# Delta-rule heads: the base inverse on GpSimd, narrow join tiles, ScalarE evictions, loops written out

### What is the reference?

```python
def step(S, inp):
    qt, kt, vt, gt, bt = inp
    S = S * gt[..., None]
    pred = jnp.einsum('bhk,bhkv->bhv', kt, S)
    delta = (vt - pred) * bt[..., None]
    S = S + kt[..., None] * delta[:, :, None, :]
    o = jnp.einsum('bhk,bhkv->bhv', qt, S)
    return (S, o)
...
q, k, v = (short_conv(hidden_states @ W, conv) for W, conv in ...)   # 4 taps, SiLU; q and k normalised
_, o = jax.lax.scan(step, S0, (q, k, v, g, beta))
normed = o * jax.lax.rsqrt(jnp.mean(o * o, -1, keepdims=True) + EPS) * norm_w
o = normed * jax.nn.sigmoid(g2)
return o.reshape(B, T, H * DV) @ Wo
```

### Which lines change?

- The 16x16 substitution moves from VectorE to GpSimd, is written on the transposed inverse, and is queued for head h+1 at the end of GpSimd's step h, behind that head's last key decays. Its blocks leave after the fifth pair level, in eight DMAs of the 16-row diagonal strips instead of one of the whole square.
- The joins move one pair level earlier. Level 16 is as before. Levels 32 and 64 multiply only the blocks that are not zero, with tiles of 32x32 and 64x64 on parts of the partitions, and ScalarE evicts both rounds of them.
- The last two pair levels (32 and 64) are evicted by ScalarE as plain copies of blocks, and VectorE only scales the queries there.
- The products with values and states follow one level earlier. The hardware loops over heads are written out on all engines, so that addresses and semaphore counts are constants.

```diff
--- before.py
+++ after.py
@@ -32,9 +32,9 @@
 NCH = N // C
 LEVELS = [1 << i for i in range(7)]
 BASE = 16
-JOINS = [bs for bs in LEVELS if bs >= BASE]
 NBLK = N // BASE
 DIAG = BASE * (C + 1)
+BL_OPS = 2 + 2 * (BASE - 2)
 HF = 4 * D
 GROUP = 64
 NWQ = KD * 2 * HF + (HF // P) * D
...
@@ -340,36 +341,39 @@
 
             def head(h):
                 sp.wait_ge(s["hp_mm"], h * 4)
-                sp.dma_start(w_head, io["w_head"][bass.ds(h, 1), :, :].rearrange("o p n -> p (o n)")
+                sp.dma_start(w_head, io["w_head"][h]
                              ).then_inc(s["head_in"], 16)
 
             def tail(h):
                 sp.wait_ge(s["wo_mm"], h * 2)
-                sp.dma_start(w_tail, io["w_tail"][bass.ds(h, 1), :, :].rearrange("o p n -> p (o n)")
+                sp.dma_start(w_tail, io["w_tail"][h]
                              ).then_inc(s["tail_in"], 16)
 
             def beta(h):
                 wait(sp, "b_kb", h)
                 wait(sp, "vb_done", h)
-                sp.dma_start(k_beta, beta_dram[bass.ds(h, 1), :].partition_broadcast(P)).then_inc(s["beta_in"], 16)
+                sp.dma_start(k_beta, beta_dram[h:h + 1, :].partition_broadcast(P)).then_inc(s["beta_in"], 16)
 
             def blocks_out(h, slot):
 
-                sp.wait_ge(s["p_ev"], h * 14 + 14)
-                sp.dma_start(square(2), k_nt2[slot][:, :, 0, :]).then_inc(s["nb_out"], 16)
-                sp.wait_ge(s["nb_out"], h * 16 + 16)
-                sp.dma_start(bl_nt[0:NBLK], on_diagonal(2)).then_inc(s["nb_in"], 16)
+                sp.wait_ge(s["p_ev"], h * 10 + 10)
+                for r in range(C // BASE):
+                    at = slice(r * BASE, (r + 1) * BASE)
+                    sp.dma_start(nb_dram.rearrange("(c r) j i -> r j c i", r=C // BASE)[r],
+                                 k_nt2[slot][at, :, 0, at]).then_inc(s["nb_out"], 16)
+                sp.wait_ge(s["nb_out"], h * 128 + 128)
+                sp.dma_start(bl_nt[0:NBLK], nb_dram).then_inc(s["nb_in"], 16)
 
             def blocks_back(h):
 
-                for q, src in enumerate((bl_x, bl_xt)):
-                    sp.wait_ge(s["bl_done"], h * 2 + q + 1)
+                for q, src in enumerate((bl_xt, bl_x)):
+                    sp.wait_ge(s["bl_done"], h * BL_OPS + BL_OPS - 1 + q)
                     sp.dma_start(on_diagonal(q), src[0:NBLK]).then_inc(s["xb_out"], 16)
-                wait(sp, "y_mm", h * 2 * len(JOINS))
+                wait(sp, "y_mm", h * 4)
                 wait(sp, "d1_mm", h)
                 sp.wait_ge(s["xb_out"], h * 32 + 32)
-                sp.dma_start(k_x, square(0)).then_inc(s["xu_in"], 16)
-                sp.dma_start(k_up, square(1)).then_inc(s["xu_in"], 16)
+                sp.dma_start(k_up, square(0)).then_inc(s["xu_in"], 16)
+                sp.dma_start(k_x, square(1)).then_inc(s["xu_in"], 16)
 
             beta(0)
             head(1)
...
@@ -747,42 +748,77 @@
             def key_transposes(h):
 
                 pe.wait_ge(s["fk_ev"], h * 14 + 14)
-                pe.wait_ge(s["p_ev"], h * 14 + 13)
+                pe.wait_ge(s["pa_ev"], h * 4 + 3)
                 for b in range(B):
                     mm = pe.transpose(ps[:, 4, b * C:(b + 1) * C], k_khat[:, 2 * b * C:(2 * b + 1) * C], ident[:])
                 mm.then_inc(s["kt_mm"], 1)
 
 
-            def inverse_y(h, slot, n):
+            def join16_y(h, slot):
+
                 for g in range(2):
-                    if n == 0:
+                    if g == 0:
                         wait(pe, "o_ev", h * 2)
-                        pe.wait_ge(s["p_ev"], h * 14 + (13 + g))
+                        pe.wait_ge(s["pa_ev"], h * 4 + 4)
                         pe.wait_ge(s["xu_in"], h * 32 + 32)
-                    else:
-                        pe.wait_ge(s["z_ev"], h * (2 * len(JOINS)) + (2 * (n - 1) + g + 1))
                     for c in range(4 * g, 4 * g + 4):
                         mm = pe.matmul(ps[:, g, (c % 4) * C:(c % 4 + 1) * C], k_nt2[slot][:, c, 0, :], k_x[:, c, :],
                                        start=True, stop=True)
                     mm.then_inc(s["y_mm"], 1)
 
-            def inverse_z(h, n):
-                bs = JOINS[n]
+            def join16_z(h):
                 for g in range(2):
-                    pe.wait_ge(s["y_ev"], h * (2 * len(JOINS)) + (2 * n + g + 1))
+                    pe.wait_ge(s["y_ev"], h * 2 + (g + 1))
                     for c in range(4 * g, 4 * g + 4):
                         at = (c % 4) * C // 2
-                        low = k_y[:, c, :].rearrange("p (n two s) -> p n two s", two=2, s=bs)[:, :, 0, :]
-                        upp = k_up[:, c, :].rearrange("p (n two s) -> p n two s", two=2, s=bs)[:, :, 1, :]
-                        if n < len(JOINS) - 1:
-                            pe.matmul(ps[:, 2 + g, at:at + C // 2], k_up[:, c, :], low, start=True, stop=True)
+                        low = k_y[:, c, :].rearrange("p (n two s) -> p n two s", two=2, s=16)[:, :, 0, :]
+                        upp = k_up[:, c, :].rearrange("p (n two s) -> p n two s", two=2, s=16)[:, :, 1, :]
+                        pe.matmul(ps[:, 2 + g, at:at + C // 2], k_up[:, c, :], low, start=True, stop=True)
                         mm = pe.matmul(ps[:, 2 + g, 256 + at:256 + at + C // 2], k_y[:, c, :], upp,
                                        start=True, stop=True)
                     mm.then_inc(s["z_mm"], 1)
 
+            def join32_y(h, slot):
+
+                pe.wait_ge(s["z_ev"], h * 2 + 2)
+                for c in range(NCH):
+                    for a in range(2):
+                        lo, up = slice(64 * a, 64 * a + 32), slice(64 * a + 32, 64 * a + 64)
+                        mm = pe.matmul(ps[up, a, c * 32:(c + 1) * 32], k_nt2[slot][lo, c, 0, up], k_x[lo, c, lo],
+                                       start=True, stop=True)
+                mm.then_inc(s["y_mm"], 1)
+
+            def join32_z(h):
+
+                pe.wait_ge(s["ja_ev"], h * 4 + 1)
+                for c in range(NCH):
+                    for a in range(2):
+                        lo, up = slice(64 * a, 64 * a + 32), slice(64 * a + 32, 64 * a + 64)
+                        pe.matmul(ps[up, 2 + a, c * 32:(c + 1) * 32], k_up[up, c, up], k_y[up, c, lo],
+                                  start=True, stop=True)
+                        mm = pe.matmul(ps[lo, 2 + a, c * 32:(c + 1) * 32], k_y[up, c, lo], k_up[up, c, up],
+                                       start=True, stop=True)
+                mm.then_inc(s["z_mm"], 1)
+
+            def join64_y(h, slot):
+
+                pe.wait_ge(s["ja_ev"], h * 4 + 2)
+                for c in range(NCH):
+                    mm = pe.matmul(ps[64:P, 0, c * 64:(c + 1) * 64], k_nt2[slot][0:64, c, 0, 64:C],
+                                   k_x[0:64, c, 0:64], start=True, stop=True)
+                mm.then_inc(s["y_mm"], 1)
+
+            def join64_z(h):
+
+                pe.wait_ge(s["ja_ev"], h * 4 + 3)
+                for c in range(NCH):
+                    mm = pe.matmul(ps[0:64, 2, c * 64:(c + 1) * 64], k_y[64:P, c, 0:64], k_up[64:P, c, 64:C],
+                                   start=True, stop=True)
+                mm.then_inc(s["z_mm"], 1)
+
             def first_values(h):
 
-                pe.wait_ge(s["z_ev"], (h + 1) * (2 * len(JOINS)))
+                pe.wait_ge(s["ja_ev"], h * 4 + 4)
                 pe.wait_ge(s["vt_sb"], h + 1)
                 for b in range(B):
                     mm = pe.matmul(ps[:, 0, b * C:(b + 1) * C], k_up[:, 2 * b, :], k_vt[:, 2 * b, :],
@@ -834,21 +870,29 @@
                 for n in range(len(LEVELS)):
                     more = chunks and n + 1 < len(LEVELS)
                     if inverse:
-                        if 2 <= n < 2 + len(JOINS):
-                            inverse_y(h, slot, n - 2)
+                        if n == 1:
+                            join16_y(h, slot)
+                        elif n == 2:
+                            join32_y(h, slot)
+                        elif n == 3:
+                            join64_y(h, slot)
+                        elif n == 4:
+                            first_values(h)
                         elif n == 5:
-                            first_values(h)
-                        elif n == 6:
                             predictions(h, slot)
                     if more:
                         pair_products(h + 1, 1 - slot, n + 1, 0)
                     next(side, None)
                     if inverse:
-                        if 2 <= n < 2 + len(JOINS):
-                            inverse_z(h, n - 2)
+                        if n == 1:
+                            join16_z(h)
+                        elif n == 2:
+                            join32_z(h)
+                        elif n == 3:
+                            join64_z(h)
+                        elif n == 4:
+                            states(h, slot)
                         elif n == 5:
```

(202 more changed lines are left out.)

### What did one profiled run look like?

One profiled execution on the slowest core, in us unless ns is written; L12 is line 12 of the kernel. 1 busy time (PEld: TensorE's weight loads), 2 busy tenths in 40 slices (PEclk: granted clock), 3 DMA queues, 4 the chain that ended last, 5 costly groups with the idle time before them and its releaser, 6 DMA issues.

```text
span 2554.9 us, 24004 instructions
## 1 busy us (share of the span) xinstructions
PE 1785.7 (70%) x8160; PEld 1190.3 (47%) x8160; DVE 1691.5 (66%) x2410; ACT 846.9 (33%) x941; POOL 415.6 (16%) x363
## 2 busy tenths in 40 slices
PE   3515656613399994467788887888877878767498
PEld 0101111213155552245666666666655766657347
DVE  6589999485111112368798888988888888874511
ACT  2322222112033330143454433444334544332330
POOL 0000000001600006222222222222222212221000
PEclk9858777856699997678899998999999999988797
DMA  6403333001255552101101111111111011111000
GB/s 228 134 17 115 115 114 115 35 0 57 103 158 174 178 156 87 49 23 44 37 28 39 43 39 46 24 43 38 34 46 40 28 38 34 39 31 32 3 0 17
DMA packets 167244, 164.91 MB, mean 65 GB/s; under 512 B 57560, under 2 KB 139032, under 8 KB 165616
## 3 DMA queue, kind: packets, MB, share of 16 engines
q1 hardware_dynamic: 162544, 151.28, 19.6%
q0 software_dynamic: 4608, 12.59, 1.5%
HBM read 119.47 MB, written 44.37 MB: 64 GB/s over the span
## 4 chain that ended last, share of the span: by engine, by line
PE 39%; DVE 23%; issue 7%; DMA 6%; POOL 4%; ACT 2%; SPq 0%; DVEq 0%; POOLq 0%; ACTq 0%
PE ps L524 5%; PE ps L743 5%; PE ps L765 5%; PE ps L611 4%; DVE arena L1587 4%; DMA arena<-diag_scratch 3%; DVE arena L1582 3%; PE ps L779 3%; PE ps L574 2%; DVE y_acc L1623 2%; PE ps L918 2%; PE ps L778 2%; PE ps L573 2%; DVE y_acc L1619 2%; POOL arena L1721 2%
## 5 line engine op out<-in xcount | busy, mean ns | idle before, releaser
L1747 POOL TENSOR_TENSOR arena<-arena 128x256 f32<-128x256 f32 x224 | 220.3, 987 | 908.0 <-PE ps L743 907.7
L743 PE MATMUL ps<-arena 128*128 128x128 f32 x1792 | 258.0, 291 | 54.8 <-DVE arena L1587 37.5
L471 PE MATMUL ps<-arena,ident 128*128 128x512 f32 x256 | 176.4, 827 | 170.5 <-DVE arena L1327 170.5
L743 PEld LDWEIGHTS ps<-arena 128*128 128x128 f32 x1792 | 237.5, 204 | 90.2 <-issue 65.2
L1582 DVE TENSOR_TENSOR arena<-arena 128x512 f32<-128x512 f32 x224 | 199.9, 892 | 48.0 <-PE ps L743 32.8
L1587 DVE COPY_PREDICATED arena<-pmask,ps 128x512 f32<-128x512 int32 x224 | 196.5, 877 | 0.0
L765 PE MATMUL ps<-arena 128*128 128x128 f32 x768 | 122.0, 325 | 104.1 <-DMA arena<-diag_scratch 103.9
L1452 DVE TENSOR_TENSOR arena<-arena,ps 48x384 f32<-48x384 f32 x32 | 17.8, 556 | 265.1 <-PE ps L524 265.1
L471 PEld LDWEIGHTS ps<-arena,ident 128*128 128x128 f32 x256 | 54.9, 237 | 292.7 <-DVE arena L1327 186.6
L611 PE MATMUL ps<-x_T,arena 128*128 128x512 f32 x384 | 176.9, 604 | 15.9 <-ACT arena L1133 11.6
L765 PEld LDWEIGHTS ps<-arena 128*128 128x128 f32 x768 | 114.6, 236 | 117.0 <-DMA arena<-diag_scratch 85.8
(11 more groups left out here) (263 smaller groups left out, 3471.6 us busy)
## 6 DMA issues: line engine op xcount, KB each, us to landing
arena<-bc_scratch SPq DMA_DIRECT2D x64, 512.0 KB, 4.5
arena<-diag_scratch SPq DMA_DIRECT2D x32, 512.0 KB, 4.9
arena<-in_w_gu SPq DMA_DIRECT2D x34, 368.0 KB, 3.2
xe_scratch<-arena SPq DMA_DIRECT2D x12, 1024.0 KB, 5.3
arena<-xe_scratch SPq DMA_DIRECT2D x32, 384.0 KB, 4.0
ye_scratch<-arena SPq DMA_DIRECT2D x32, 384.0 KB, 2.9
diag_scratch<-arena SPq DMA_DIRECT2D x18, 512.0 KB, 3.2
arena<-in_w_d SPq DMA_DIRECT2D x34, 256.0 KB, 3.3
```

The source lines that it names most:

```text
L471: mm = pe.matmul(ps[:, 4 * (1 - l) + 2 * e + hf, :], ident[:], mb_yc[:, e, hf * HALF:(hf + 1) * HALF], start=(n == 0), stop=(n == DS - 1))
L743: mm = pe.matmul(ps[:, 4 + g, (c % 4) * C:(c % 4 + 1) * C], k_khat[:, c * C:(c + 1) * C], up, start=True, stop=True)
L1747: pool.tensor_tensor(v, v, hi, ALU.mult).then_inc(s["fk_ev"], 1)
```

### What were the times without the change?

| | |
|---|---|
| time, median of three runs | 2552.54 us (2550.68 to 2556.6) |
| profiled execution: its own time / its span | 2556.73 us / 2554.9 us |
| busy: PE, DVE, ACT, POOL | 1785.7, 1691.5, 846.9, 415.6 us |
| share of the chain that ended last | PE 39%, DVE 23%, issue 7%, DMA 6%, POOL 4%, ACT 2% |
| instructions of PE, DVE, ACT, POOL | 8160, 2410, 941, 363 |

### What did the forecast say?

It took order, not a full engine, to bound the 79 us head, with PE the limit afterwards. Gains of 8+8+4+1 less 5 and 3 gave 13 us a head, 208 us off 2552, shaded to 2355 us, range 2280 to 2450.

### Did it help?

New time over old: 1.1159, so slower.

The kernel after took 2847.95 us (median of four runs), the one before 2551.61 us: a ratio of 1.1159, 95% interval 1.1138 to 1.1181. It is 296 us slower.

A forecast was written before the change was run, and what follows sets the result against it.

The forecast's parts named there:

- The sum: Per head: gains for inverse, DMA, evictions and issue less GpSimd and ScalarE delays, 13 us; sixteen heads, 208 us off 2552.
- 8 us of inverse: First stretch of a head: the base inverse, about 8 us of VectorE's work, leaves VectorE.
- 8 of DMA: Blocks' two DMA legs, 2.56 and 5.58 us: most would lie under VectorE's work between heads and first pair levels.
- 4 of evictions: Evictions taken off VectorE, counted as 4 us a head gained.
- 1 of issue: Loops over heads: unrolling removes short issue gaps, counted as 1 us a head gained.
- 5 and 3 come: Added costs per head: 5 us of GpSimd's delay and 3 us of ScalarE round trips.
- VectorE drops from 67 to about 50 us a head: VectorE's busy time falls as base inverse, four predicated copies (3.5 us) and two join levels' evictions (5 us) leave.
- ScalarE's round trips: Short dependent evictions on ScalarE: some 7 us more work a head, counted as 3 us of delay.
- GpSimd needs 15 to 18 us: Base inverse on GpSimd: thirty small dependent operations at an estimated 15 to 18 us, some 5 us still delaying.
- the two delays that were named: GpSimd's inverse, with the DMA behind it, delays the 16-level join and the next head's first key decay, some 5 us.
- strongest way to a slower kernel: GpSimd operations over 1 us each, inverse 35 us, next key decays blocked, ScalarE adding: head 80 us, 2575 us; slower: 0.05.
- PE becomes the limit: PE keeps 60 to 65 us a head, its narrow tiles being more numerous, and limits the head once VectorE is relieved.

### Why was the prediction wrong?

The prediction was 2355 us, 8% faster; the kernel takes 2848 us, 12% slower than 2552. The main cause of the loss is that two steps on the ring from head to head (the chain of waits that each head closes with the next) were queued behind work of other heads:

- **The join evictions in ScalarE's queue, 166 us.** The change let ScalarE copy the joins at 32 and 64 out of PSUM. The copies take 0.4 to 0.6 us, but they stand behind the SiLU, the softplus and the norm of other heads. PE waited 3.9 us for the copy at 32 and 8.8 us for the one at 64 in a head, and its granted clock was 0.73 and 0.62 in those stretches. With the four evictions on VectorE instead the kernel took 2681.8 us, and the clock there was 1.00 and 0.96.
- **The transfers of the inverse behind beta's load in SyncE's queue, 120 us.** Beta's load for head h+2 needs GpSimd's scaled values of head h+1, which come after the inverse of head h and two key decays. The blocks stood behind it, started 4.4 us after the inverse's end, and then took about 4.1 us for the leg out, where they took 2.5 with beta's load behind them. With nothing changed but the order of the two in the queue the kernel took 2728.0 us.

Both corrected, with the pair copies moved too, the kernel took 2602.1 us, 246 of the 296 us back (166 and 120 are 286, so the two overlap in part). The pair copies did nothing: with the join evictions on VectorE the kernel took 2681.8 us with the pair copies left on ScalarE and 2688.4 with them on VectorE. Leaving out GpSimd's substitution operations as well gave 2543.8 us, 58 us less. That is the price of these operations where they stand, and not that of the move: the kernel before does the same work on VectorE, and it was not run without it.

Where a head grew can be read from PE's records (medians of the heads between 1300 and 2400 us). Before, it is 46.2 us from the start of the last pair product to the join at 16, and 31.9 us from there to the start of the next last pair product, 78 in all; after, 37.1 and 62.0, or 99. One pair level with two projections now lies behind the join instead of ahead of it, about 9 us (1726.0 to 1735.4 in the kernel before). Set against that, the way to the join gained nothing from the earlier inverse, and the joins and values behind it lost about 21 us. With the evictions on VectorE the second part is 51.1 us; with beta's load moved instead the first is 32.4 and the second 58.3; with both they are 32.4 and 49.8, a head of 82.

Point by point:

- *The sum: 8 us of inverse, 8 of DMA, 4 of evictions and 1 of issue go, 5 and 3 come.* The 21 us of gains did not show: even with both queues put right a head takes 82 us, where it was 78 before and 66 by the forecast. Less work on an engine shortens a head only where the next step can start sooner. The sum took the inverse's 8 us on VectorE and the 8 us of DMA as idle time of the whole core ("all engines wait"), but in the stretch of the transfers VectorE was busy for 6.8 of 8.9 us (third busy figure; the first is PE's):

```profile
1733.50:1742.40 8.90, 1.93 (x6) 0.62 (x4) 6.81 (x8) 1.03 (x1) 0.00 (x0) 0.87 0.60 133
```

- *VectorE drops from 67 to about 50 us a head.* It did, to 53. But it had 14 us less to do and stood idle for 34 us more, 46 of 99 us where it had been 12 of 80.
- *ScalarE's round trips cost 3 us.* This is the cost that was mis-sized most: moving them away gave 10.4 us a head. The durations of the copies were summed, and the queue was not read. The order of ScalarE's program was there to read: `join32_rows` behind `front_silu` and `front_abs`, `join64_rows` behind `front_silu(1)` and `post_rms`.
- *The 8 us of DMA are hidden.* They were not: the two legs took 4.35 and 5.54 us on the chain. The inverse did end sooner, 21 us after the start of the last pair product where it had been 37, but SyncE's next instruction in line was beta's load, for which the sum had no term; its place cost 7.5 us a head. In the kernel before the same order cost nothing, because there VectorE's inverse ended at 1733.4 us, long after the scaled values at 1720.6.
- *GpSimd needs 15 to 18 us, and 5 us of it show.* Near in both: 17 us in the trace, and 4.3 us a head (68 us in all) less when it was left out of the kernel after, 3.6 when both queues were right. What showed was PE's wait for the next head's first key decays, one of the two delays that were named. The forecast's strongest way to a slower kernel, operations of over 1 us that make the inverse 35 us long, did not occur: four of the 28 took over 1 us. (Its time does not follow from its own head either: 80 us instead of 79 is 16 us more, 2568 and not 2575.) A slower kernel came another way.
- *PE becomes the limit at 60 to 65 us, since the narrow tiles are more numerous.* PE's busy time was 69 us in a head of 99; it waited for copies, for GpSimd and for DMA. The narrow tiles were not what cost: the products of all joins took PE about 22 us in a head before and about 16 after. The rise is the clock: the 112 pair products of a head took 15.6 us before and 20.7 after, 285 and 345 ns each.
- *Unrolling removes issue gaps, 1 us a head.* With only the loops written out the kernel before took 2556.5 us against 2557.6: nothing either way.

What stays open: with both queues put right and the substitution left out the kernel is only 0.45% below the one before, though its way to the join at 16 is 29 us, where before it was 37 without the moved pair level. What is lost lies behind the join: 50 us, where before it was 41 with that level. The trace shows PE waiting there 4.7 us a head for the copy of the first values, again behind a norm in ScalarE's queue, and 3.7 us for VectorE's difference of the second values. That these are the price of moving joins and values one pair level earlier while the front work of ScalarE and VectorE stayed is argued from the traces and not shown; no run undid the shift alone.

### What carries over to other kernels?

Before an eviction is moved to a less busy engine, read what stands ahead of it in that engine's program and what that waits for: PE waited 8.8 us for a copy of 0.59 us that stood behind a SiLU whose input was not there, on an engine that was 33% busy. When a producer moves earlier, follow its result through every in-order queue it passes, the DMA issuer's too, since an order that cost nothing (beta's load ahead of the blocks) can become the limit. And count relieved work as gain only where the chain of waits ran through it and the next step can use it.

### What did the runs show of the hardware?

GpSimd's small operations are cheap alone and slow beside some of VectorE's. On 64 partitions and 14 to 56 columns 20 of the 28 in a head took 0.21 to 0.29 us; some that ran beside a VectorE operation with two SBUF inputs took much longer (start, us, engine, line), here first GpSimd's, then VectorE's, of the kernel after:

```profile
1854.48 1.33 POOL L1832 TENSOR_TENSOR y_acc<-y_acc 64x44 f32<-64x44 f32 x1
1855.89 1.20 POOL L1834 TENSOR_TENSOR y_acc<-y_acc 64x44 f32<-64x44 f32 x1
1857.17 0.27 POOL L1832 TENSOR_TENSOR y_acc<-y_acc 64x50 f32<-64x50 f32 x1
```

```profile
1854.47 1.22 DVE L1608 TENSOR_TENSOR arena<-arena 128x1024 f32<-128x1024 f32 x1
1855.73 1.22 DVE L1610 TENSOR_TENSOR arena<-arena 128x1024 f32<-128x1024 f32 x1
1856.87 1.21 DVE L1629 TENSOR_TENSOR x_tok<-x_tok,ps 128x1024 f32<-128x1024 f32 x1
```

The operations of 1.33 and 1.20 us end with VectorE's L1608 and L1610; beside L1629, which reads one input from PSUM, the next take 0.27 us. The Trainium skill, "GPSIMD Engine Reference", section "1. Specifications", says that GpSimd's SBUF interfaces are shared with VectorE, with contention where a VectorE instruction has two SBUF inputs; these rows agree.

The other surprise is the clock. PE's eight matmuls of a pair level take 0.95 us or 2.00 us in one head, and the longer form came behind waits of PE, whatever it waited for: at 1867.4 us behind 3.87 us for GpSimd, at 1907.4 behind 3.94 and at 1926.7 behind 8.82 us for ScalarE. The granted clock was 0.50 (1.2 GHz) in these three places, and 1.00 (2.4 GHz) at 1894.4 us, where PE had worked without a wait since 1882.0.
